# The output squares on ScalarE, the normalised rows in front of the deltas, the root between two layings of blocks

**Profile.** How to read it: one execution, slowest core, us unless ns; L and a number is a source line. 1 busy time by engine, 2 the same in 40 slices (tenths; PEclk the granted TensorE clock), 3 DMA queues, 4 the chain that set the end, 5 groups by cost and what they waited for, 6 DMA issues and landing times.

```text
span 677.9 us, 15446 instructions
## 1 busy us (share of the span) xinstructions
PE 495.2 (73%) x5290; PEld 449.0 (66%) x5290; DVE 475.3 (70%) x1031; ACT 333.9 (49%) x871; POOL 245.3 (36%) x287
## 2 busy tenths in 40 slices
PE   2578799898989599475000098888576699999992
PEld 1267799897878578245000088777465599998992
DVE  4889444456689886897799379988873754456665
ACT  4662255555668688730950145445524255555540
POOL 1548710053054010413799563331045350044044
PEclk9868799999989799698655599999865799999997
DMA  9993576688422000005300316443313154366335
GB/s 228 297 358 124 184 238 222 195 277 269 154 78 62 1 0 1 0 2 74 117 0 0 117 28 168 123 137 93 113 48 108 63 163 126 111 182 176 96 110 163
DMA packets 87486, 84.81 MB, mean 125 GB/s; under 512 B 35333, under 2 KB 79797, under 8 KB 87157
## 3 DMA queue, kind: packets, MB, share of 16 engines
q1 hardware_dynamic: 64480, 53.78, 27.3%
q0 software_dynamic: 6144, 16.79, 7.9%
q10 hardware_dynamic: 16788, 13.27, 6.7%
HBM read 42.35 MB, written 41.45 MB: 124 GB/s over the span
## 4 chain that ended last, share of the span: by engine, by line
PE 46%; DVE 16%; DMA 11%; POOL 9%; issue 7%; ACT 6%; SPq 4%; POOLq 0%; ACTq 0%; DVEq 0%
PE ps L426 11%; PE ps L427 10%; PE ps L428 10%; DMA xin<-sorted_x 5%; PE ps L690 3%; PE ps L727 3%; POOL U L1592 3%; POOL tmpP L1586 3%; DMA sorted_x<-zero 3%; POOL sorted_x L1488 2%; PE ps L958 2%; PE ps L904 2%; DVE xres L1817 2%; SPq L471 1%; DVE ysum L1876 1%
## 5 line engine op out<-in xcount | busy, mean ns | idle before, releaser
L1787 DVE TENSOR_TENSOR a<-sil,ps 128x176 f32<-128x176 f32 x124 | 41.4, 335 | 106.1 <-ACT sil L1134 105.0
L1488 POOL DMA_INDIRECT sorted_x<-xn,posi x64 | 67.2, 1049 | 79.2 <-issue 65.3
L1134 ACT ACTIVATE sil<-ps 128x176 f32<-128x176 f32 x124 | 39.3, 317 | 101.4 <-PE ps L428 98.9
L426 PE MATMUL ps<-w2h,al 88*128 (+1 forms) x248 | 82.3, 332 | 1.0 <-DVE al L1800 0.8
L426 PE MATMUL ps<-w13h,xl 128*128 (+1 forms) x216 | 71.9, 333 | 4.3 <-issue 3.7
L427 PE MATMUL ps<-w2l,ah 88*128 (+1 forms) x248 | 71.4, 288 | 0.0
L428 PE MATMUL ps<-w2h,ah 88*128 (+1 forms) x248 | 71.0, 286 | 0.0
L427 PE MATMUL ps<-w13l,xh 128*128 (+1 forms) x216 | 71.0, 329 | 0.0
L428 PE MATMUL ps<-w13h,xh 128*128 (+1 forms) x216 | 71.0, 329 | 0.0
L1501 POOL DMA_INDIRECT yg<-sorted_y,posi x32 | 32.8, 1026 | 92.5 <-DMA sorted_y<-ysb 75.5
L958 PE MATMUL ps<-R,ttp 64*64 64x64 f32 x384 | 14.6, 232 | 69.3 <-DMA ttp<-inv_in 65.1
(11 more groups left out here) (247 smaller groups left out, 1452.6 us busy)
## 6 DMA issues: line engine op xcount, KB each, us to landing
xin<-sorted_x SPq DMA_DIRECT2D x92, 128.0 KB, 2.5
sorted_y<-ysb SPq DMA_DIRECT2D x92, 128.0 KB, 2.0
sorted_x<-zero SPq DMA_DIRECT2D x8, 736.0 KB, 14.5
kept_w13h<-w13h ACTq DMA_DIRECT2D x18, 176.0 KB
kept_w13l<-w13l ACTq DMA_DIRECT2D x18, 176.0 KB
w13h<-kept_w13h SPq DMA_DIRECT2D x18, 176.0 KB, 3.3
w13l<-kept_w13l SPq DMA_DIRECT2D x18, 176.0 KB, 3.7
r<-in_L_ffn_w_dram SPq DMA_DIRECT2D x16, 176.0 KB, 5.3
```

The costliest lines, as they stand in the source:

```text
L426: pe.matmul(dst, ll, rh, start=start, stop=False, **kw)
L1134: act.activation(t["sil"][:, q % 2, :], ps[:, q % 2, 0:HID], ACT.Silu).then_inc(s["silu_ok"], 1)
L1488: pool.indirect_dma_start(sorted_x[g][:, :], bass.IndirectOffsetOnAxis(ap=ffn[f]["posi"][:, g, n * TOP + k:n * TOP + k + 1], axis=0), rows ...
L1787: v.tensor_tensor(t["a"][:, q % 2, :], t["sil"][:, q % 2, :], ps[:, q % 2, HID:UP], ALU.mult).then_inc(s["a_ok"], 1)
```

**Starting point.**

| what | value |
|---|---|
| time, median of 3 runs | 680.16 us (673.27 to 681.04) |
| the profiled execution's own time | 680.0 us |
| its span | 677.9 us |
| granted TensorE clock, mean | 0.877 |
| PE busy | 495.2 us (73%) |
| DVE busy | 475.3 us (70%) |
| ACT busy | 333.9 us (49%) |
| POOL busy | 245.3 us (36%) |
| last chain by engine | PE 46%, DVE 16%, DMA 11%, POOL 9%, issue 7%, ACT 6% |

**Computes.**

```python
x = x + 0.5 * ffn(layernorm(x), ...)
...
def step(S, xs):                       # per head, in order of time
    qt, kt, vt, gt, bt = xs
    S = S * exp(gt)
    pred = einsum('bhk,bhkv->bhv', kt, S)
    delta = (vt - pred) * bt
    S = S + einsum('bhk,bhv->bhkv', kt, delta)
    return S, einsum('bhk,bhkv->bhv', qt, S)
...
o = gated_delta_rule(q, k, v, g, beta)
o = o * rsqrt(mean(o * o, -1) + 1e-5) * norm_weight
o = o * silu(gate)
x = x + o.reshape(b, t, 384) @ Wo
x = x + 0.5 * ffn(layernorm(x), ...)
```

**Patch.** ScalarE gets a new piece, the squares of a chunk's outputs, with its own semaphore; VectorE starts its mean square at the sum. ScalarE's list is reordered: squares and normalised rows come before the copies of the deltas, and the root of the mean square comes between the decay blocks and the query blocks. TensorE waits for the last deltas' copies before turning rows from one step earlier.

```diff
@@ -416,7 +416,7 @@
 
         "l2_var l2_dev l2_off l2_xn l2_t l2_hi l2_lo l2_s l2_sT l2_st l2_sc "
 
-        "ost_ok osd_ok on_ok ot_ok oh_ok ol_ok wo_ok wo_ev").split()
+        "osq_ok ost_ok osd_ok on_ok ot_ok oh_ok ol_ok wo_ok wo_ev").split()
     s = {n: sem(n) for n in names + [f"xin{r}" for r in range(XR)] + [f"yst{r}" for r in range(YR)]
          + [f"yg{r}" for r in range(GR)]}
 
@@ -982,7 +982,7 @@
 
             def turn_rows(c):
                 pe.wait_ge(s["l2_xn"], NG * (c + 1))
-                if c + LN2 >= NC:
+                if c + LN2 >= NC - 1:
                     pe.wait_ge(s["dlt_ok"], NG * NC)
                 for g in range(NG):
                     for k in range(KD):
@@ -1341,6 +1341,14 @@
                     e = act.copy(qkv[:, c * NG + g, 2 * QK:FEAT], ps[:, 4 + g, 0:VD])
                 e.then_inc(s["o_ev"], 1)
 
+            def output_squares(c):
+                act.wait_ge(s["o_ev"], c + 1)
+                act.wait_ge(s["R_ok"], NG * min(c + 2, NC))
+                if c > 0:
+                    act.wait_ge(s["ost_ok"], c)
+                act.activation(osq[:, :, :], qkv[:, c * NG:(c + 1) * NG, 2 * QK:FEAT],
+                               ACT.Square).then_inc(s["osq_ok"], 1)
+
             def high(c):
                 for g in range(NG):
                     act.wait_ge(s["ot_ok"], NG * c + g + 1)
@@ -1406,16 +1414,18 @@
                     outputs(c - 1)
                 if 2 <= c < NC + 2:
                     high(c - 2)
+                if 0 < c <= NC:
+                    output_squares(c - 1)
+                if LN2 <= c < NC + LN2:
+                    rows(c - LN2)
                 if c < NC:
                     deltas(c)
                 if 0 < c < NC:
                     set_decayed(c)
+                if 0 < c <= NC:
+                    deviation(c - 1)
                 if 0 < c < NC - 1:
                     set_grown(c + 1)
-                if LN2 <= c < NC + LN2:
-                    rows(c - LN2)
-                if 0 < c <= NC:
-                    deviation(c - 1)
                 if LN2 <= c < NC + LN2:
                     high_rows(c - LN2)
                     raw_scores(c - LN2)
@@ -2106,11 +2116,8 @@
 
             def mean_square(c):
                 cs = slice(c * NG * H, (c + 1) * NG * H)
-                ov = qkv[:, c * NG:(c + 1) * NG, 2 * QK:FEAT]
                 rms = small["orms"][:, :, :].rearrange(flat)[:, cs]
-                v.wait_ge(s["o_ev"], c + 1)
-                v.wait_ge(s["R_ok"], NG * min(c + 2, NC))
-                link(v.tensor_tensor(osq[:, :, :], ov, ov, ALU.mult))
+                v.wait_ge(s["osq_ok"], c + 1)
                 link(v.tensor_reduce(rms, osq[:, :, :].rearrange("p g (h d) -> p (g h) d", h=H), AX_X, ALU.add))
                 v.tensor_scalar(rms, rms, 1.0 / DV, EPS, ALU.mult, ALU.add).then_inc(s["ost_ok"], 1)
```

**After the run.** The kernel now needs 1.0% less time.

| | before | after |
|---|---|---|
| median, 21 runs each | 679.59 us (672.39 to 681.96) | 672.89 us (665.17 to 678.28) |
| ratio after to before | | 0.9895, 95% interval 0.9869 to 0.9921 |
| profiled execution: its own time, its span | 680.0, 677.9 us | 673.75, 671.7 us |
| granted TensorE clock, mean | 0.877 | 0.873 |
| DVE busy | 475.3 us | 468.5 us |

The change takes 1.05% off, 7.1 us of 679.59, with 5.4 to 8.9 as the interval; the medians lie 6.7 us apart. The medians here are over all runs, and the ratios over those within 1.5% of the fastest of the same kernel, which leaves out 4 of the 21 after the change (the medians of all 21 have the ratio 0.9901). The runs spread over 9.6 us before and 13.1 us after. So the steps of the chunk loop, which repeat within 0.02 us where the clock is full, say more on the cause than the totals do.

The account below looks back on a forecast made before the run. VectorE and the TensorE-ScalarE chain were taken as about equally long in the chunk loop, both losing 0.9 to 1.0 us a step; seven steps and the tail, 8 x 0.9 = 7.2 us, gave 673 us, range 666 to 680.

Parts of the forecast that it names:

- TensorE's wait for the rows goes: Chunk loop: TensorE turns the rows as soon as the state update is over, some 1.2 us earlier than before.
- its list shortens by the square alone: VectorE in the chunk loop: still waits about 0.97 us, now for a delayed update, so only the square's 0.97 us goes.
- the push on the deltas: ScalarE in the chunk loop: square and rows, 1.9 us together, fill its 1.18 us idle gap and delay the deltas 0.5 to 0.7.
- 0.9 us in each of eight steps: Chunk loop: both sides lose 0.9 to 1.0 us a step; seven steps and the tail give 8 x 0.9 = 7.2 us.
- The way to slower that was named: Chunk loop: late VectorE offsets stall ScalarE before the deltas copy, 0.5 us a step plus lost overlap, about 684 us; over 2% slower 0.02.

**Why the prediction was right in its number and half wrong in its reason.**

**The number.** Forecast was 673 us, between 666 and 680; measured were 672.89 us against 679.59, a ratio of 0.9895 (0.9869 to 0.9921).

**The main cause.** ScalarE's normalised rows moved from behind the two layings of blocks (decay and query factors, on the diagonals of TensorE's weights) to the front of the deltas' copies. In a steady step of the chunk loop TensorE turned the rows 5.19 us after the step's first product, that of the deltas, and 3.65 us with the change; VectorE's wait of 0.97 us for the root of the mean square went too, as the rows no longer stand before the root in ScalarE's list. The step fell from 14.38 to 13.20 us. A kernel that moves the rows alone (with TensorE's wait for the deltas' copies that belongs to them) has a step of 13.19 us and takes 672.65 us against 678.03, ratio 0.9909 (0.9874 to 0.9944). A kernel that moves the square alone has a step of 14.46 us and takes 677.4 us against 678.57, ratio 0.9998 (0.9958 to 1.0039). With the root alone moved, VectorE's wait for it was gone and the step was 14.72 us, in one execution, as TensorE still waited for the rows. No kernel moved the rows and kept the root late, so how the gain is shared between the two waits is not shown.

**Right: TensorE's wait for the rows goes.** It was said that the rows would be turned right behind the update, some 1.2 us earlier. They are, 1.54 us earlier (3.65 against 5.19), and the wait of 1.48 us for them is gone.

**Wrong: "its list shortens by the square alone".** The prediction held that VectorE would wait about as long as before, for a delayed update, and that the step would fall by the square taken off its list. VectorE does wait as long (0.89 against 0.97 us), but the update is not delayed: it starts 2.12 us behind the deltas before (447.85 - 445.73) and after (434.97 - 432.85), since TensorE's own list has the products of the queries with the old state in front of it. Its first half is there 3.06 us behind the deltas, and in a kernel with the new order and the square still on VectorE, VectorE came there at 3.07. So the square filled a gap that is there anyway. Taking it away opened a wait of 0.89 us in its place; what shortened the step was the end of two other waits, 0.97 for the root and 0.19 for TensorE's predict (1.16 together, the step lost 1.18). That kernel, with the square still on VectorE, has the same step, 13.20 us, with VectorE never waiting, and takes 672.25 us against 678.57, ratio 0.9898.

**Mis-sized: the push on the deltas.** Half a microsecond and more was put down for the deltas' copies behind square and rows. The first of the two starts 0.40 us later (1.35 us behind the step's first product against 0.95), and the last ends 0.09 us later (2.22 against 2.13): before, ScalarE waited another 0.22 us between the two for the second product, and now it does not. TensorE's update, which needs them, starts at 2.12 in both.

**Mis-sized: 0.9 us in each of eight steps.** The two traces show 1.18 and 1.20 in the steady steps c4 and c5 and 1.48 in c6, but 0.10 in c3, 0.86 in c1 and c2 together and 1.50 from c7 to the loop's end. The first step, where nothing of the change is at work yet, was 0.98 longer in the profiled execution after, at a granted clock of 0.69 against 0.80. The sum is 5.34 us of loop. The spans differ by 6.2: before the loop 1.48 us were lost and behind it 2.34 gained, where the two kernels do the same work; no reason is known for either, and runs of one kernel differ by more. So that 8 x 0.9 = 7.2 met the medians' 6.7 is partly luck: the steady steps gave more than 0.9, others less, and the reason given for VectorE's share was another one.

**The way to slower that was named did occur, once.** The fear was that VectorE's offsets come late, so that ScalarE stands still in front of the rows and the deltas' copies with it. In step c3, the first with rows, that happens, and TensorE's update waits for the copies. The timeline after:

```profile
420.25 1.09 ACT L1391 ACTIVATE xn<-xres,offset,rstd 128x256 f32<-128x256 f32 x2 [0.37 <-DVE offset L2164]
...
421.25 0.83 ACT L1380 COPY dlt<-ps 128x384 f32<-128x384 f32 x2
```
```profile
421.76 1.61 PE L972 MATMUL ps<-dlt,kEp 64*64 64x64 f32 x48 [0.70 <-ACT dlt L1380]
```

That step gained 0.10 us instead of 1.2. With the rows alone moved ScalarE waited 1.66 us for the offsets there, and the step took 15.08 us against 14.83 before. In that kernel's steady steps ScalarE still waits 0.44 us for the offsets, and it costs nothing: the update starts 2.12 us behind the step's first product, as before.

**Where the square and the root did count.** In steps c1 and c2 there are no rows yet. In the kernel with the square and the rows moved, c1 took 10.11 us against 9.51 before, and VectorE's wait for the first root grew from 0.49 to 1.69 us (the square stands in ScalarE's list ahead of it), and c2 took 10.71 against 11.36: together 20.82 against 20.87, nothing. The kernel with the square alone has the same list and the same wait of 1.69 us there, and its c1 took 10.12 us, but its c2 took 11.91: a granted clock of 0.50 for 3.3 us of that step, and not the square, made the two steps 22.02 us long. The root's new place alone saved 0.33 us there, and all three parts together 0.86. These fractions of a microsecond are below what the timed runs resolve. From c7 to the loop's end the profiled executions of the seven kernels differ by up to 3.4 us, with granted clocks of 0.73 to 0.84, and no share in it is claimed for any part.

**What to carry to other kernels.**

Work taken off an engine's list is worth what the next wait of that engine leaves of it: look at what the engine meets right behind the removed instruction, and if what releases it was only just in time, the gain turns into a wait there. In a loop where several engines meet, look for the engine that others wait for (here ScalarE, with 7 us of work in a step of 14) and put the pieces that start another engine's long chain into its idle time, ahead of those that are needed late. When one change moves several pieces, run each piece alone: the square, which looked like the main one, was worth nothing in the steady steps here. And before a difference of a single stretch is put down to an edit, compare its granted clock: 1.2 us of clock looked like the price of the square.

**What the runs showed of the hardware that was not expected.**

The first root of the loop carries the load of ScalarE's table, 1.28 us in both kernels, and it sits on the chain of waits in both. After the change:

```profile
401.84 1.28 ACT L1385 ACT_TABLE_LOAD   x1
403.14 0.21 ACT L1385 ACTIVATE sm_ostd<-sm_orms 128x12 f32<-128x12 f32 x1
```

It is the only load of the root's line in either kernel, though squares and copies stand between the roots of the steps that follow. The Trainium skill, page "ScalarE: Activation LUTs", section "What ACT_TABLE_LOAD costs", gives 1283 ns for the load, which agrees with the trace, and 1380 ns more for a drain, which this trace does not show: the root runs 1.30 us behind the start of the load and the preceding blocks end as it starts.

The first chunk step, with the same instructions in every kernel, took 7.12 us at a mean granted clock of 0.80 before and 8.10 us at 0.69 after. TensorE had stood idle for about 65 us ahead of it in both (65.09 and 65.63), waiting for a transfer, and began at a granted clock of 0.50 (1.2 GHz). It rose to 1.00 (2.4 GHz) about 2.9 us into the step in one execution and about 5.1 us in the other. The seven kernels' executions line up by this, from 7.12 us at 0.80 to 8.10 us at 0.69: about 1 us of scatter that no edit caused.

The clock also fell in the middle of the loop in one execution and not in another, after the same instructions. At the end of step c1 TensorE was busy for 0.48, 0.20 and 0.67 us of three successive microseconds in the kernel with the square alone, and for 0.49, 0.21 and 0.67 in the kernel with square and rows. The first fell to 0.50 some 0.3 us later and stayed there for 3.3 us; the second kept 1.00. The lines show a microsecond a little later, first of the one, then of the other (the third figure from the end is the granted clock):

```profile
403.60:404.60 1.00, 1.00 (x25) 1.00 (x24) 0.99 (x2) 0.79 (x2) 0.00 (x0) 0.50 0.00 0
```
```profile
407.13:408.13 1.00, 0.85 (x30) 0.83 (x30) 0.98 (x2) 0.80 (x2) 0.00 (x0) 1.00 0.00 0
```
